# The first MoE of a fused transformer step: two of its four token groups computed sparsely, with rows sorted by expert

## The chip, the cores and the metric

One core of one Trainium2 chip runs the whole program. The metric is the device time of one execution in microseconds. TensorE, VectorE (DVE in the rows), ScalarE (ACT) and GpSimd (POOL) each work through a list of instructions of their own in order; SyncE (SP) issues the loads and stores. They wait for each other on semaphores only.

## The reference

`x` is 16 tiles of 128 tokens by 128 features, `ctx` 16 tiles of 128 tokens by 96. Four layers add to `x`, each on a LayerNorm of it:

```python
x = x + xattn0(layernorm(x), ctx)   # one head of 128, softmax over the 128 context tokens of the same tile, bias on q, k, v
x = x + moe0(layernorm(x))          # 8 experts 128 -> 256 -> 128, relu, top 2 by softmax probability
x = x + xattn1(layernorm(x), ctx)   # 16 heads of 64, then an output projection
x = x + moe1(layernorm(x))          # gate is an MLP with selu, 8 experts 128 -> 512 -> 128, top 2
```

The part that changes is `moe0`:

```python
probs = softmax(xt @ Wg); topw, topi = top_k(probs, 2); topw /= sum(topw)
combine = sum(one_hot(topi, 8) * topw[..., None], axis=1)      # 8 weights per token, 6 of them zero
h = relu(einsum('nd,edf->enf', xt, W1)); y = einsum('enf,efd->end', h, W2)
out = einsum('ne,end->nd', combine, y)
```

It needs 2 of the 8 experts per token. All arithmetic is fp32, or a product of two-part float32r splits.

## The kernel before

Tokens stay in SBUF in `xs`, a tile per 128 tokens; `GT` = 4 tiles make a group, there are `G` = 4 groups. In the names A is the first attention, B the first MoE, C the second attention, D and E the second MoE.

Every group passes through all eight experts of the first MoE (dense). On TensorE an expert is `hidden(g, e)`: for both halves of its 256 hidden features three float32r matmuls of 512 tokens (high and low parts of xT and W1, `mm_parts`, line 457 in the rows as all of `mm`), and `output(g, e)`: 4 tiles by 2 halves of 128x128 fp32 matmuls, which show as 16 instructions `ps<-w,hid`. ScalarE applies `relu` to two banks (L970); VectorE adds each of the 4 tiles, weighted, to `xs` (L1271) and thereby releases the bank.

The order is written by hand. TensorE runs the next expert's `hidden` ahead of `output` of the current one. Between the experts of group g stand the steps of the attention of group g + 1: LayerNorm on VectorE (`moments`; the power -0.5 is GpSimd's `power`, L356; `scale`, L1167), transposes, q, k, v, scores, the exponential, transposes, attend, then the second LayerNorm, the gate's logits and the top-2 routing on VectorE. Three groups run in a hardware loop on each engine, the fourth behind it, with the second attention's first q (`first_q`) between its last two experts. GpSimd rounds and splits weights into two parts: `w1l` early, `wq1`, `wk1`, `wv1` around the end of the last group (`split_weights`, L393 and L394).

Ahead of the first group, in the head, TensorE also computes K and V of the second attention for the first two tiles (`first_k`, `first_v`), between the steps of group 0's attention. ScalarE rounds W1 to float32r there (L989, L991).

The second attention runs 16 bodies, one per tile, on all engines, in a hand-written order too; the second MoE follows, which gathers and scatters by matmuls with 0/1 matrices. SP issues all loads in one queue, the largest (W1, W2, 1 MB each) early, and the second MoE's 4 MB during the first MoE.

## Time and profile before

| | |
|---|---|
| time, median of 3 runs | 453.55 us (452.99 to 453.76) |
| profiled execution: time, span | 454.02 us, 452.3 us |
| granted TensorE clock, mean over the span | 0.981 |
| first expert starts; second attention's first scores | 29.2 us; 162.0 us |
| busy: TensorE, VectorE, ScalarE, GpSimd | 91%, 70%, 56%, 23% |

A row of a timeline gives the start, the duration, the engine, the source line and operation, output and inputs by the program's names, and how often it follows itself; brackets hold the idle time of the engine ahead of it and what ended it. PEld is TensorE's weight load, which overlaps with matmuls. Matmuls are pipelined, so the distance from start to start is their price, not their duration. A granted clock of 1.00 is 2.4 GHz, 0.5 is 1.2 GHz.

### The profile page before, as it was taken

What the parts mean: (1) busy time and instruction counts of PE and PEld (TensorE: products, weight loads), DVE (VectorE), ACT (ScalarE), POOL (GpSimd) and SP (SyncE); (2) the same over time, 40 slices, a digit from 0 to 9 for tenths busy, and PEclk for the clock granted to TensorE, in tenths of its full rate; (3) what the DMA queues carried; (4) which work ended last, traced back from release to release, by engine and by line L of the source; (5) the groups of instructions that cost most, each with busy time, mean ns of one, the idle gap of its engine ahead of it and who ended that gap; (6) DMA issues with size and microseconds to landing.
All of it is one profiled execution on the core that took longest, in us unless ns stands there. A gap on an engine that the chain in (4) does not pass through costs nothing.

```text
span 452.3 us, 10093 instructions
## 1 busy us (share of the span) xinstructions
PE 413.3 (91%) x3512; PEld 352.0 (78%) x3512; DVE 318.8 (70%) x941; ACT 251.4 (56%) x705; POOL 103.7 (23%) x185
## 2 busy tenths in 40 slices
PE   2989999999979979999999999999999898977797
PEld 1758998988979968888888888888888775757576
DVE  2355766676666467788888888888887786748664
ACT  1554443443424356688767678777678665840323
POOL 1440010010121541221324332233431126202200
PEclk9989999999989988999999999999999999999999
DMA  6910002700000000000000000000000000000003
GB/s 186 322 48 17 2 1 78 312 0 17 0 0 1 10 1 2 10 1 3 11 1 10 1 6 7 2 2 0 1 3 1 1 2 2 1 1 0 1 2 94
DMA packets 8410, 13.16 MB, mean 29 GB/s; under 512 B 1288, under 2 KB 6768, under 8 KB 7856
## 3 DMA queue, kind: packets, MB, share of 16 engines
q1 hardware_dynamic: 8368, 12.61, 8.5%
q8 instruction: 25, 0.41, 0.4%
q14 instruction: 17, 0.14, 0.1%
HBM read 11.56 MB, written 1.05 MB: 28 GB/s over the span
## 4 chain that ended last, share of the span: by engine, by line
PE 54%; issue 25%; ACT 10%; DVE 8%; POOL 1%; DMA 1%; SPq 1%; POOLq 0%; DVEq 0%; ACTq 0%
PE ps L457 46%; ACT pb L1019 9%; PE ps L605 6%; DVE qk L1439 1%; DVE qk L1356 1%; DMA bv0r<-in_bv 1%; DVE xng L1167 1%; SPq L262 1%; DVE qT L1356 1%; ACT pb L1117 1%; POOL rstd L356 1%; DVE kT L1356 0%; DVE xs L1271 0%; PE ps L852 0%; PE ps L657 0%
## 5 line engine op out<-in xcount | busy, mean ns | idle before, releaser
L356 POOL TENSOR_TENSOR rstd<-var,neghalf 128x4 f32<-128x4 f32 x29 | 29.4, 1015 | 236.8 <-DVE var L1161 236.8
L1019 ACT ACTIVATE pb<-ps,nmax 128x128 f32<-128x128 f32 x256 | 78.8, 396 | 3.1 <-DVE nmax L1324 3.1
L457 PEld LDWEIGHTS ps<-w,hid 128*128 128x128 f32 x512 | 63.2, 195 | 3.3 <-issue 0.7
L457 PE MATMUL ps<-w,hid 128*128 128x128 f32 x512 | 63.8, 279 | 0.5 <-DVE xs L1271 0.5
L970 ACT ACTIVATE hid<-ps 128x512 f32<-128x512 f32 x64 | 37.9, 597 | 42.7 <-PE ps L457 39.9
L1271 DVE SCALAR_TENSOR_TENSOR xs<-ps,w,xs 128x128 f32 (+1 forms) x128 | 36.0, 344 | 28.0 <-PE ps L457 25.8
L1347 DVE TENSOR_TENSOR pb<-pb,psums 128x512 f32<-128x512 f32 x64 | 48.5, 758 | 2.2
L1324 DVE TENSOR_REDUCE nmax<-ps 128x4 f32<-128x512 f32 x64 | 41.2, 686 | 9.9 <-PE ps L457 9.9
L1011 ACT COPY pb<-ps 128x512 f32<-128x512 f32 x48 | 26.8, 590 | 31.1 <-PE ps L605 31.1
L605 PE MATMUL ps<-ident,pb 128*128 128x128 f32 x256 | 36.1, 284 | 0.5 <-DVE pb L1347 0.5
L457 PE MATMUL ps<-pb,v 128*64 128x128 f32 x512 | 35.2, 279 | 1.4 <-DVE pb L1331 1.4
L457 PEld LDWEIGHTS ps<-pb,v 128*64 128x64 f32 x512 | 27.5, 137 | 7.1 <-issue 3.4
L605 PEld LDWEIGHTS ps<-ident,pb 128*128 128x128 f32 x256 | 28.1, 143 | 5.4 <-DVE pb L1347 1.5
L1019 ACT ACTIVATION_READ_ACCUMULATOR pb<-ps,nmax 128x1 f32 x128 | 32.1, 251 | 0.0
L457 PE MATMUL ps<-wo,headsT 128*128 128x128 f32 x256 | 31.3, 275 | 0.7 <-issue 0.7
L457 PEld LDWEIGHTS ps<-wo,headsT 128*128 128x128 f32 x256 | 29.8, 192 | 0.9 <-issue 0.9
L457 PE MATMUL ps<-xTh,w1h 128*128 128x512 f32 x64 | 29.2, 456 | 0.2 <-DVE xTl L1249 0.2
L1336 DVE TENSOR_REDUCE psums<-pb 128x4 f32<-128x512 f32 x32 | 22.0, 686 | 8.0 <-ACT pb L1019 7.5
L1117 ACT COPY pb<-ps 128x1024 bf16<-128x1024 bf16 x8 | 7.6, 1022 | 34.0 <-PE ps L852 34.0
L457 PE MATMUL ps<-xTl,w1h 128*128 128x512 f32 x64 | 26.0, 406 | 0.0
L457 PE MATMUL ps<-xTh,w1l 128*128 128x512 f32 x64 | 25.8, 404 | 0.0
L457 PE MATMUL ps<-qk 64*128 64x128 f32 x256 | 19.5, 293 | 4.6 <-ACT pb L1019 4.6
(239 smaller groups left out, 876.4 us busy)
## 6 DMA issues: line engine op xcount, KB each, us to landing
w<-in_W SPq DMA_DIRECT2D x2, 1024.0 KB, 9.3
ewis<-in_ewi SPq DMA_DIRECT2D x1, 2048.0 KB
ewos<-in_ewo SPq DMA_DIRECT2D x1, 2048.0 KB
xs<-in_x SPq DMA_DIRECT2D x4, 256.0 KB, 11.3
out_x<-xs SPq DMA_DIRECT2D x4, 256.0 KB, 2.9
ctxg<-in_ctxT SPq DMA_DIRECT2D x4, 192.0 KB, 2.9
ctxg<-in_ctxT SPq DMA_DIRECT2D x7, 96.0 KB, 2.1
wq<-in_Wq SPq DMA_DIRECT2D x1, 512.0 KB, 8.9
```

What stands on the lines that cost most here:

```text
L356: pool.tensor_tensor(rstd[:], var[:], neghalf[:], ALU.pow).then_inc(sem("ln_rstd"), 1)
L457: return pe.matmul(dst, lhsT, rhs, start=start, stop=stop)
L605: last = pe.transpose(ps[4 + a][:, h, :], prob[2 * u + a][:, h, :], ident[:])
L970: last = act.activation(hidB[e % 2][f], ps[F0 * (e % 2) + f][:].rearrange("p t n -> p (t n)"), ACT.Relu)
L1011: act.copy(probT[2 * u + a][:], ps[4 + a][:]).then_inc(sem(f"C_pT{u}{a}"), 1)
L1019: last = act.activation(prob[2 * u + a][:, h, :], ps[2 + a][:, h, :], ACT.Exp, bias=nmax[2 * u + a][:, h:h + 1], accum_out=psums[2 * u + a ...
L1117: act.copy(pickT[:, GT * q:GT * (q + 1), :, :], bank).then_inc(sem("E_pickT"), 1)
L1271: last = dve.scalar_tensor_tensor(xt, ps[4 + e % 2][:, t:t + 1, :], tile(GT * g + t, w0)[:, 0, e:e + 1], xt, ALU.mult, ALU.add)
L1324: dve.tensor_reduce(nmax[2 * u + a][:], ps[2 + a][:], AX.X, ALU.max, negate=True)\
L1336: link(dve.tensor_reduce(psums[2 * u][:], prob[2 * u][:], AX.X, ALU.add))
L1347: dve.tensor_tensor(prob[k][:], prob[k][:], stretch(psums[k][:].unsqueeze(2), 2, P), ALU.mult)\
L1356: dve.tensor_scalar((kT, qT)[b % 2][(b // 2 + 1) % 2][:, 6:8, :, :], ps[1][:].rearrange("p (c j) n -> p c j n", j=2), (1.0, DH ** -0.5)[b ...
```

## The change

Groups 0 and 1 stay dense; groups 2 and 3 become sparse. Each token of the latter has two (token, expert) rows. For these VectorE computes slots: rows of one expert get consecutive places in a region of the DRAM buffer `xd` (`b_slots`, after ranks that TensorE counts with 0/1 matmuls, `b_rank`). GpSimd scatters the normalised rows there, one indirect DMA for each tile and choice, 16 in all. VectorE makes a list of the 128-row chunks that hold rows, at most 23, with their expert and place. SP loads each chunk, TensorE transposes it, multiplies by its expert's W1 (copied by VectorE to a fixed place) and W2 in fp32, ScalarE does relu and copies y out of PSUM, and SP stores it to `yd`. The second attention's LayerNorm of a tile of groups 2 and 3 needs its MoE result: GpSimd gathers two rows per token back, and VectorE adds them, weighted, 8 tiles in the bodies of the second attention.

Besides: the loops are written out; the attention of groups 0 and 1 runs ahead of the first expert, with banks and buffers of its own for odd groups; `first_k` and `first_v` move behind the last dense expert; the maximum of the first attention goes into the exponential as a bias, with its sum (four instructions a group); V's bias is added to `xs` by GpSimd (`pre_bias`); the scaling of the LayerNorms of groups 2 and 3 moves from VectorE to ScalarE (`a_scale`), with the factors from GpSimd (`power_act`); V's copy moves to ScalarE; `hidden` uses two PSUM banks instead of four; the load of the second MoE's weights moves behind the context loads of the second attention.

```diff
+DENSE = G // 2
+PT = (G - DENSE) * GT
+CH = 2 * PT + E8 - 1
+REGION = PT + 1
...
+FETCH = 8
...
+            _, ends = nc.values_load_multi_w_load_instructions(
+                tails[0:1, :], engines=[mybir.EngineType.SP], min_val=0, max_val=(ROOM - 1) * P,
+                skip_runtime_bounds_check_because=listed)
+            for r in ends:
+                sp.dma_start(xrows[bass.ds(r, P), :], zeros[:]).then_inc(sem("X_tail"), 16)
+            sp.wait_ge(sem("X_lists"), 2)
+            at = []
+            for c in range(0, CH, FETCH):
+                at += nc.values_load_multi_w_load_instructions(
+                    chunk_r[0:1, c:min(c + FETCH, CH)], engines=[mybir.EngineType.SP], min_val=0, max_val=ROOM - 1,
+                    skip_runtime_bounds_check_because=listed)[1]
...
+            sp.wait_ge(sem("X_tail"), 16 * (1 + E8))
+            for g in range(DENSE, G):
+                sp.wait_ge(sem(f"X_sc{g % 2}"), 16 * 2 * GT)
+            sp.wait_ge(sem("B_h"), F0 * E8 * DENSE)
...
+            def load_chunks(i):
+                wait(sp, "X_tr", 2 * (i - NX + 1))
+                for c in range(2 * i, min(2 * i + 2, CH)):
+                    sp.dma_start(xload[i % NX][:, c % 2, :], xd[bass.ds(at[c], 1), :, :].rearrange("a p d -> p (a d)"))\
+                        .then_inc(sem(f"X_in{i % NX}"), 16)
...
+            pairs = (CH + 1) // 2
+            for i in range(NX - 1):
+                load_chunks(i)
+            for i in range(pairs):
+                if i + NX - 1 < pairs:
+                    load_chunks(i + NX - 1)
+                store_chunks(i)
...
+            def scatter(g):
+                pool.wait_ge(sem("X_slots"), g - DENSE + 1)
+                for t in range(GT):
+                    for k in range(2):
+                        pool.indirect_dma_start(xrows, bass.IndirectOffsetOnAxis(ap=slots[:, GT * g + t, k:k + 1], axis=0),
+                                                xng[g % 2][:, t, :], None).then_inc(sem(f"X_sc{g % 2}"), 16)
...
+            def gather_back(b):
...
+                wait(pool, "C_back", b - DENSE * GT - 1)
+                for k in range(2):
+                    pool.indirect_dma_start(gathered[b % 2][:, k, :], None, yd.rearrange("c p d -> (c p) d"),
+                                            bass.IndirectOffsetOnAxis(ap=yslots[:, b, k:k + 1], axis=0))\
+                        .then_inc(sem(f"C_in{b % 2}"), 16)
...
+            def power_act(n, i):
+                pool.wait_ge(sem("ln_var"), n + 1)
+                chain.link(pool.tensor_tensor(rstdA[:, i, :], var[:], neghalf[:], ALU.pow))
+                chain.link(pool.tensor_tensor(shiftA[:, i, :], mv[:, :, 0], rstdA[:, i, :], ALU.mult))
+                pool.tensor_tensor(shiftA[:, i, :], zero4[:], shiftA[:, i, :], ALU.subtract).then_inc(sem("ln_rstd"), 1)
...
+            power(3)
+            dispatch_constants()
+            for i in range(2):
+                power_act(4 + i, i)
+                pre_bias(DENSE + i)
+            for i in range(2):
+                power_act(6 + i, i)
+                scatter(DENSE + i)
...
+            pool.wait_ge(sem("C_first"), 4)
+            for i in range(2):
+                pool.wait_ge(sem(f"X_sc{i}"), 16 * 2 * GT)
+            pool.wait_ge(sem("X_tail"), 16 * (1 + E8))
+            split_weights(wq1[:], wqh[:], wql[:], "C_w")
             for n in range(B + 5):
                 power(first + n)
+                if DENSE * GT <= n + 2 < B:
+                    gather_back(n + 2)
                 if n < B:
...
+            def transpose_chunk(c):
+                pe.wait_ge(sem(f"X_in{c // 2 % NX}"), 32 * (c // 2 // NX + 1) if c < CH - 1 else 32 * (c // 2 // NX) + 16)
...
+                wait(pe, "X_xT", c)
+                pe.transpose(ps[3][:, 0, :], xload[c // 2 % NX][:, c % 2, :], ident[:]).then_inc(sem("X_tr"), 1)
+            def hidden_chunk(c):
+                pe.wait_ge(sem("X_xT"), c + 1)
+                pe.wait_ge(sem("X_w1"), c + 1)
+                wait(pe, "X_relu", c - 1)
+                for f in range(F0):
+                    last = mm(ps[c % 2][:, f, :], w1c[c % 2][:, f, :], xTc[c % 2][:])
+                last.then_inc(sem("X_h"), 1)
...
+            def output_chunk(c):
+                if c % FETCH == 0:
+                    of_chunk.extend(nc.values_load_multi_w_load_instructions(
+                        chunk_e[0:1, c:min(c + FETCH, CH)], engines=[mybir.EngineType.PE], min_val=0, max_val=E8 - 1,
+                        skip_runtime_bounds_check_because=listed)[1])
+                pe.wait_ge(sem("X_relu"), c + 1)
+                wait(pe, "X_yout", c)
+                for f in range(F0):
+                    last = mm(ps[2][:, 0, :], hTc[c % 2][:, f, :], w2[:, bass.ds(of_chunk[c], 1), f, :],
+                              start=f == 0, stop=f == F0 - 1)
+                last.then_inc(sem("X_y"), 1)
...
             a_project_k(0)
             a_project_qv(0)
             a_scores(0)
+            a_project_k(1)
+            a_transpose(0)
+            a_project_qv(1)
+            a_attend(0)
+            a_scores(1)
+            a_transpose(1)
+            a_attend(1)
+            b_transpose(0)
+            b_logits(0)
...
+            hidden(0)
+            steps = {0: a_project_k, 1: a_project_qv, 2: a_scores, 3: a_transpose, 4: a_attend, 6: b_transpose, 7: b_logits,
+                     9: b_rank}
+            for E in range(DENSE * E8):
+                if E + 1 < DENSE * E8:
+                    hidden(E + 1)
+                output(E)
+                if E in steps:
...
+                if E == 0:
+                    b_transpose(1)
+                if E == 1:
+                    b_logits(1)
...
+                if E == 5:
+                    a_scores(3)
...
+                if E == 10:
+                    b_transpose(3)
+                if E == 11:
+                    b_logits(3)
+                if E == 13:
+                    b_rank(3)
...
+            pe.wait_ge(sem("B_y_out"), DENSE * E8)
+            pe.wait_ge(sem("X_slots"), 1)
+            for i in range(4):
+                first_k(i)
+            for b in range(2):
+                first_v(b)
+            pe.wait_ge(sem("X_lists"), 2)
+            transpose_chunk(0)
+            transpose_chunk(1)
+            hidden_chunk(0)
+            for c in range(CH):
+                if c + 2 < CH:
+                    transpose_chunk(c + 2)
+                if c + 1 < CH:
+                    hidden_chunk(c + 1)
+                output_chunk(c)
+                if c == 15:
+                    first_x()
...
+            a_exp(1)
+            a_copy_pT(1)
+            b_copy_xT(0)
+            b_copy_xTh(0)
+            b_exp(0)
+            for E in range(DENSE * E8):
+                relu(E)
+                if E == 0:
+                    a_scale(2)
+                if E == 1:
...
+                    b_copy_xTh(1)
+                    b_copy_xT(2)
+                    a_exp(3)
+                if E == 8:
+                    b_exp(2)
+                    a_copy_pT(3)
+                if E == 10:
+                    a_scale(G + 1)
+                if E == 11:
...
+                if E == 12:
+                    b_exp(3)
             for i in range(4):
-                act.wait_ge(sem("C_k_first"), i + 1)
-                act.copy(kT[0][:, 2 * i:2 * i + 2, :, :], ps[i][:].rearrange("p (c j) n -> p c j n", j=2))\
-                    .then_inc(sem("C_k_first_out"), 1)
+                first_k(i)
...
-                experts(g, g + 1)
+                first_v(b)
+            for c in range(CH):
+                act.wait_ge(sem("X_h"), c + 1)
+                wait(act, "X_y", c - 1)
+                act.activation(hTc[c % 2], ps[c % 2][:, 0:F0, :], ACT.Relu).then_inc(sem("X_relu"), 1)
+                act.wait_ge(sem("X_y"), c + 1)
+                if c % 2 == 0:
+                    wait(act, f"X_st{c // 2 % 2}", 16 * (c // 4))
+                act.copy(yc[c // 2 % 2][:, c % 2, :], ps[2][:, 0, :]).then_inc(sem("X_yout"), 1)
...
+            def copy_w1(c):
...
+                wait(dve, "X_h", c - 1)
+                dve.tensor_copy(w1c[c % 2][:].unsqueeze(1), w1[:, bass.ds(of_chunk[c], 1), :, :]).then_inc(sem("X_w1"), 1)
+            def copy_xT(c):
+                dve.wait_ge(sem("X_tr"), c + 1)
+                wait(dve, "X_h", c - 1)
+                dve.tensor_copy(xTc[c % 2][:], ps[3][:, 0, :]).then_inc(sem("X_xT"), 1)
...
+            dve.wait_ge(sem("a_in"), 16 * 8)
+            dve.tensor_scalar(bq0s[:], bq0c[:], P ** -0.5, None, ALU.mult).then_inc(sem("bias"), 1)
+            a_norm(1)
+            a_max(0)
+            a_max(1)
+            a_add(0)
+            b_norm(0)
+            b_split_xT(0)
+            a_add(1)
+            b_norm(1)
+            b_shift(0)
+            b_route_dense(0)
+            a_norm(2)
+            for E in range(DENSE * E8):
+                if E == E8 - 1:
+                    b_split_xT(1)
+                add_expert(E)
...
+                if E == 5:
+                    a_max(3)
+                if E == 7:
+                    b_shift(2)
+                if E == 8:
+                    b_route(2)
+                    a_add(3)
+                    b_norm(3)
+                if E == 9:
+                    b_slots(2)
+                if E == 11:
+                    b_shift(3)
+                if E == 12:
+                    b_route(3)
+                if E == 13:
+                    b_slots(3)
+                    list_chunks()
+                if E == 14:
+                    list_returns()
+            dve.wait_ge(sem("X_lists"), 2)
+            dve.wait_ge(sem("ln_rstd"), 2 * G)
+            for c in range(-2, CH):
+                if c + 2 < CH:
+                    copy_w1(c + 2)
+                    copy_xT(c + 2)
+                if c in (2, 5, 18):
+                    c_norm({2: 0, 5: 1, 18: 2}[c])
+                if c == 17:
+                    dve.wait_ge(sem("C_xT"), 2)
+                    xh, xl = xT2[0]
+                    dve.tensor_tensor(xl, ps[6][:, 0:2, :], xh.bitcast(F32), ALU.subtract).then_inc(sem("C_xl"), 2)
...
                 peak(b, 1)
                 tiles = norm_tiles(b)
+                if DENSE * GT <= b + 3 < B:
+                    combine(b + 3)
```

## Rows read from the trace of the kernel before

**Rows 1.** The page of the kernel before, part 1: busy us, share of the span, instructions.

```profile
PE 413.3 (91%) x3512; PEld 352.0 (78%) x3512; DVE 318.8 (70%) x941; ACT 251.4 (56%) x705; POOL 103.7 (23%) x185
```

**Rows 2.** Stages: stretch, its length, busy us of each engine (instructions), granted clock, DMA.

```profile
0.00:29.20 29.20, 18.63 (x72) 12.45 (x72) 9.94 (x37) 11.59 (x18) 10.41 (x26) 1.00 0.71 215
29.20:62.10 32.90, 32.87 (x216) 29.33 (x217) 20.93 (x96) 13.72 (x24) 2.02 (x2) 0.95 0.02 8
62.10:95.00 32.90, 32.34 (x226) 29.01 (x225) 22.37 (x101) 13.72 (x24) 2.02 (x2) 1.00 0.34 134
...
162.00:400.00 238.00, 224.27 (x2090) 189.41 (x2090) 191.43 (x438) 171.79 (x574) 68.93 (x127) 0.99 0.01 3
400.00:452.30 52.30, 41.10 (x477) 33.81 (x475) 33.06 (x100) 14.37 (x20) 5.32 (x14) 0.97 0.08 21
```

**Rows 3.** Timeline of TensorE: start, us, instructions; a slow stretch, then a fast one.

```profile
30.60 0.63 PE L457 MATMUL ps<-xTh,w1l 128*128 128x512 f32 x1
31.02 0.63 PE L457 MATMUL ps<-xTh,w1h 128*128 128x512 f32 x1
...
53.39 0.48 PE L457 MATMUL ps<-xTh,w1h 128*128 128x512 f32 x1
...
56.58 0.48 PE L457 MATMUL ps<-xTh,w1h 128*128 128x512 f32 x1
...
58.06 1.95 PE L457 MATMUL ps<-w,hid 128*128 128x128 f32 x16
59.85 0.60 PE L511 MATMUL ps<-ident,xng 128*128 128x128 f32 x4
```

**Rows 4.** Timeline of VectorE in the head of the kernel.

```profile
21.64 1.13 DVE L1225 SCALAR_TENSOR_TENSOR xs<-ps,ssum,xs 128x128 f32<-128x128 f32 x4 [1.81 <-PE ps L457]
22.80 0.87 DVE L1156 BATCH_NORM_STATS2 stats<-xs 128x6 f32<-128x128 f32 x4
23.71 0.38 DVE L1159 BATCH_NORM_AGGREGATE mv<-stats 128x2 f32<-128x6 f32 x4
...
25.43 1.12 DVE L1167 TENSOR_SCALAR xng<-xs,mv,rstd 128x128 f32<-128x128 f32 x4 [1.13 <-POOL rstd L356]
```

**Rows 5.** Groups of GpSimd's instructions by line and shape: busy us, mean ns, idle before.

```profile
L356 POOL TENSOR_TENSOR rstd<-var,neghalf 128x4 f32<-128x4 f32 x29 | 29.4, 1015 | 236.8 <-DVE var L1161 236.8
...
L427 POOL TENSOR_TENSOR some<-here 128x16 bf16<-128x16 bf16 x3 | 1.5, 508 | 26.8 <-DVE here L1431 26.8
...
L319 POOL MEMSET var<- 128x4 f32 x1 | 0.1, 103 | 0.0
```

**Rows 6.** The same groups for ScalarE.

```profile
L970 ACT ACTIVATE hid<-ps 128x512 f32<-128x512 f32 x64 | 37.9, 597 | 42.7 <-PE ps L457 39.9
...
L1031 ACT COPY xT_all<-ps 128x128 f32<-128x128 f32 x13 | 3.5, 266 | 8.6 <-PE ps L659 7.6 <-PE ps L657 1.0
...
L989 ACT CAST w1h<-w 128x1024 fp32r<-128x1024 f32 x1 | 1.0, 1034 | 0.0
...
L1026 ACT CAST xT<-ps 128x256 fp32r<-128x256 f32 x1 | 0.4, 372 | 1.5 <-PE ps L642 1.5
```

**Rows 7.** Timeline of SP's queue: the issue of one load.

```profile
1.85 0.42 SPq L262 DMA_DIRECT2D wk<-in_Wk  x1
```

**Rows 8.** DMA issues by line: times, KB each, us from issue to landing.

```profile
ctxg<-in_ctxT SPq DMA_DIRECT2D x7, 96.0 KB, 2.1
```

**Rows 9.** SP's load of one value into a register: ns, start us.

```profile
L308 SPq TENSOR_LOAD <-nchi x1: 465/465/465, 426.2 to 426.2; - x1
```

**Rows 10.** Groups of VectorE by shape: a split and a copy out of PSUM.

```profile
L1317 DVE TENSOR_TENSOR xTh<-ps,xTh 128x128 fp32r<-128x128 f32 x8 | 2.3, 282 | 0.0
...
L1496 DVE COPY xc<-ps 128x256 f32<-128x256 f32 x1 | 0.4, 426 | 0.9 <-PE ps L457 0.9
```

**Rows 11.** Timeline of all engines around the third group border.

```profile
123.71 3.98 DVE L1167 TENSOR_SCALAR xng<-xs,mv,rstd 128x128 f32 x4 [1.12 <-POOL rstd L356]
...
124.75 2.35 POOL L394 TENSOR_TENSOR wql<-wq,wqh 128x1024 fp32r<-128x1024 f32 x1
```

More of the change, by code:

```diff
@@ L189, in build, with words @@
         rest, rest_p = vA[:, 0:2, :], vA[:, 2, :]
+        def words(buffer, first, n):
+            return buffer[:].rearrange("p t e -> p (t e)")[:, first:first + n]
+        region = words(w_e, 0, E8)
+        steps128 = words(w_e, 16, E8)
+        chunk_no = words(w_e, 24, CH)
+        upto = words(w_e, 48, E8 * E8).rearrange("p (a e) -> p a e", a=E8)
+        slotf = words(topD, 0, 2 * B).rearrange("p (t k) -> p t k", k=2)
+        n_chunks, end_chunk, first_chunk, delta = (words(topD, 32 + E8 * i, E8) for i in range(4))
+        zsum = words(topD, 64, 2 * PT).rearrange("p (t k) -> p t k", k=2)
+        slots = words(topiD, 0, 2 * B).bitcast(I32).rearrange("p (t k) -> p t k", k=2)
+        yslots = words(topiD, 32, 2 * B).bitcast(I32).rearrange("p (t k) -> p t k", k=2)
+        chunk_e = words(topiD, 64, CH).bitcast(I32)
+        tails = words(topiD, 110, E8).bitcast(I32)
+        chunk_r = words(rank, 0, CH).bitcast(I32)
+        rk = words(rank, 96, GT * E8).rearrange("p (t e) -> p t e", e=E8)
+        chosen = is_k[:].rearrange("p k t e -> p (k t e)").rearrange("p (t k e) -> p t k e", t=B, k=2)
+        flat16 = rt16[:].rearrange("p k t e -> p (k t e)")
+        cex, cstart = more[:, 0:CH], more[:, CH:2 * CH]
+        xd = nc.dram_tensor("xd", (ROOM, P, P), F32, kind="Internal").ap()
+        xrows = xd.rearrange("c p d -> (c p) d")
+        yd = nc.dram_tensor("yd", (CH, P, P), F32, kind="Internal").ap()
+        listed = "the vector engine makes it from counts of rows and bounds it"
         ps = [stack.enter_context(nc.psum_tensor(f"ps{i}", [P, GT, P], F32)) for i in range(8)]
@@ L358, in _ @@
+            chain = Chain(pool, "pool")
             pool.wait_ge(sem("filled"), 2)
             power(0)
+            pre_bias(0)
+            power(1)
             for n in range(2):
@@ L510, in b_transpose @@
                 for t in range(GT):
[L511 removed]
+                    last = pe.transpose(banks_a(n)[1][:, t, :], xng[n % 2][:, t, :], ident[:])
                 last.then_inc(sem("B_tr"), 1)
@@ L536, in output @@
                 last.then_inc(sem("B_y"), 1)
-            def experts(g, n=None):
-                steps = {0: a_project_k, 1: a_project_qv, 2: a_scores, 3: a_transpose, 4: a_attend, 6: b_transpose}
-                b_logits(g)
-                hidden(g, 0)
-                for e in range(E8):
-                    if n is None and e == E8 - 2:
-                        first_x()
-                    if e + 1 < E8:
-                        hidden(g, e + 1)
-                    if n is None and e == E8 - 1:
-                        pe.wait_ge(sem("B_relu"), 2 + E8 * g + e)
-                        first_q()
-                    output(g, e)
-                    if n is not None and e in steps:
-                        steps[e](n)
@@ L636, in scores @@
                 last.then_inc(sem(f"C_s{u}"), 1)
-            def first_x():
-                pe.wait_ge(sem("C_ln"), 2)
-                for b in range(2):
-                    last = pe.transpose(ps[6][:, b, :], xn[b][:], ident[:])
-                last.then_inc(sem("C_xtr"), 2)
             def transpose_x(b):
@@ L732, in project_out @@
                 last.then_inc(sem("C_out"), 1)
-            experts(G - 1)
+            first_q()
             for b in range(B):
@@ new lines, in a_scale @@
+            def a_scale(n):
+                act.wait_ge(sem("ln_rstd"), (4 if n < G else 6) + n % 2 + 1)
+                i = n % 2
+                if n < G:
+                    act.wait_ge(sem("B_tr"), n - DENSE + 1)
+                else:
+                    act.wait_ge(sem("A_tr"), n - G + 1 + DENSE)
+                for t in range(GT):
+                    last = act.activation(xng[i][:, t, :], xs[:, GT * (DENSE + i) + t, :], ACT.Identity,
+                                          scale=rstdA[:, i, t:t + 1], bias=shiftA[:, i, t:t + 1])
+                last.then_inc(sem("A_ln" if n < G else "B_ln"), 1)
@@ L1282, in _ @@
-            dve.wait_ge(sem("x_in0"), 16)
-            a_norm(0)
-            dve.wait_ge(sem("a_in"), 16 * 6)
-            for step in (a_copy_v, a_shift, a_sum, a_add, b_split_xT):
-                step(0)
-            for g in range(1, G):
-                dve.wait_ge(sem(f"x_in{g}"), 16)
-            with dve.Fori(0, G - 1) as g:
-                chain.loop(g, 20)
-                experts(g, g + 1)
-            chain.end(G - 1)
-            dve.wait_ge(sem("const"), CONST)
+                dve.tensor_tensor(xTl[:], xTB(n), xTh[:].bitcast(F32), ALU.subtract).then_inc(sem("B_xTl"), 1)
```

548 lines of the change are left out of this document (359 added, 189 removed).

## The prediction

> **What bounds the kernel now.** The busy shares come first: TensorE is busy 91% of the span, so no other engine can be the bound over the whole [rows 1]. Cut by stage, the same holds inside the first MoE: each pass over a group takes 32.9 us and TensorE is busy for 32.87 and 32.34 us of it; VectorE has a third of its time free there [rows 2]. So TensorE instructions taken out of these passes shorten the kernel, as long as nobody else becomes late. The timeline of TensorE prices one dense expert: from one hidden layer's start to the next is 56.58 - 53.39 = 3.19 us, of which the 16 output matmuls take 1.79 (58.06 to 59.85) and the 6 hidden ones 1.40 [rows 3]. A group is 8 x 3.19 = 25.5 us of experts, and with 0.6 us idle the other 32.9 - 25.5 - 0.6 = 6.8 us are the attention and routing of the next group. The head of the kernel is no matmul stage: of 29.2 us TensorE is busy 18.6, and the end of it is a chain through VectorE, GpSimd and ScalarE [rows 2, 4]. The second attention starts at 162.0 (its first scores); all behind it, 290 us, stays nearly as it is. I therefore work out when it starts now.
>
> **Head.** Two attentions now run before the first expert, the 16 + 8 matmuls for the second layer's first K and V leave it. Following group 0: the first transposes wait for eight loads instead of six, 0.8 us later; its scores end at 17.6 and the maximum at 18.3; the exponentials, now four of 128x128, each with a sum to be read behind it (0.27 and a little more each [rows 6], 1.5), at 19.8. ScalarE then does group 1's copies of xT and K (0.6 each) and half of w1's rounding (1.0) before group 0's probabilities, 22.7, then q, v and the other half, 25.0 [rows 6]. VectorE has group 1's maximum (to 25.2) ahead of a_add(0): 1.35, statistics 0.87 + 0.38 and a short addition, power 1.02 on GpSimd and scaling 1.12 [rows 4, 5], to 30.4. With transposes and two copies (1.9) and xT's split (0.7) hidden(0) comes at 33.1 instead of 29.2. Then there is a new wait. ScalarE's list has b_exp(0) ahead of relu(0), and VectorE reaches b_shift(0) only after splitting xT, a_add(1) and the whole LayerNorm of group 1: 33.05 + 1.35 + 1.5 + 1.15 + 1.15 + 0.45 = 38.7. b_exp 0.25 and two relus of 0.6 [rows 6] follow, so hidden(1) starts at **40.4** (30.6 before), after some 6 us of idle TensorE. The attention of group 1 is done by then, which was 6.8 us of TensorE in a pass, so this alone costs 3 us net.
>
> **Dense experts.** Sixteen of them: 16 x 3.19 - 1.40 = 49.6 us; attention and routing of groups 2 and 3, 2 x 6.8 = 13.6; transposes, logits and rank counts on top about 2.0. Together 65.2, to 105.6. After an idle the granted clock is at its lower level for a while: the hidden matmuls from 30.60 on are issued 0.43 us apart instead of 0.235, at 1.2 instead of 2.4 GHz [rows 3]. Eight such cost 8 x 0.195 = 1.6 us, with the tail 1.7: to 107.3.
>
> **The scatters.** This is the term I trust least and that decides. GpSimd issues, in this order: the power of group 2's second norm, 8 scatters of group 2, the power of group 3's second norm (power_act(7)), 8 scatters of group 3. scatter(2) waits for b_slots(2), which VectorE reaches after expert 9. Counted from the end of output(8): expert sum 1.13, routing 2.4, a_add(3) 1.35, moments 1.5, the next expert sum 1.13, slots 1.0, so 8.6 us. Behind the 8 scatters stand power 1.02 and two small operations at about 0.45 each [rows 5], then ScalarE's a_scale with four 128x128 at 0.27 [rows 6]: 3.2 us. TensorE is at b_transpose(3), which waits for all this, at 7.6 us (0.8 attend, 0.4 rank, 2 x 3.19). The stall is 8.6 + 8c + 3.2 - 7.6 = 4.2 + 8c, where c is how long one indirect DMA of 128 rows holds GpSimd. No row shows one. Below it lies 0.10 us, the cheapest GpSimd instruction (or 0.42, the issue of a DMA on SP's queue); above it 2.1 us, the time to landing of a small load, if GpSimd were held till then [rows 5, 7, 8]. Such a DMA has 128 row addresses worked out in software, so I take the nearest small software operation, the power, **1.02**: the stall is **12.4 us**. ScalarE is the one that stands still (a_scale heads its queue at expert 10), so relu(11) and with it everything of TensorE is late; VectorE only waits. A stall of that length brings the slow spell once more, 1.7. The last dense output ends at 107.3 + 12.4 + 1.7 = 121.4 = T.
>
> The Trainium skill (DMA: Bandwidth & Descriptors, Latency and other measured facts) gives about 1 us until the first byte of a DMA that GpSimd's software issues; if that were c, the stall would be 12.2 us by estimate.
>
> **From dense to sparse.** b_slots(3) is through at T - 3.4. Then 8 x 1.02 = 8.2 of issue, 2.1 landing, 2.1 for the first chunk load behind it [rows 8]: T + 9.0. SP's own work (8 zero stores at 0.42, list loads at 0.47 [rows 7, 9]) fits inside if one load brings eight entries. TensorE covers most of it with the moved K and V: expert sum 1.1, then 16 matmuls K and 8 V, 7.2 us at full clock, to T + 8.3. The sparse part starts at 130.4.
>
> **Sparse experts.** Per chunk TensorE has one transpose 0.12, four 128-row fp32 matmuls at 0.22: 1.0 us. But the chain is longer: output(c) 0.5, ScalarE's copy of y 0.27, its relu 128x256 0.37 and gaps, as both stand in one queue in this order [rows 6]: **1.25 us**. VectorE's two copies, 0.43 + 0.28, fit under it [rows 10]. Filling 2.1, 22 x 1.25 = 27.5. On top: three LayerNorms on VectorE's queue, which go through GpSimd, 0.6 each above what the two-chunk lead hides; three list loads of 0.5 on TensorE. And GpSimd's three weight splits run here. In the trace four xng scalings that else take 1.12 us took 3.98 beside the split of wq (2.35 for its second half) [rows 4, 11]: VectorE's SBUF copy of w1 will wait in the same way. I take 0.7 per split above the lead, 2.1 (between 0, all hidden, and 3 x 2.35 = 7.0). Sum 35.0, to 165.4. first_q 3.0, eviction and start 1.0: second attention at **169.4**, 7.4 us later than before.
>
> On that lock the Trainium skill (SBUF — State Buffer, Who interferes with whom) says that whoever of VectorE and GpSimd takes the shared pair first keeps it for the whole instruction, and that software descriptors are held up by it too; by that rule, taken at its worst for the splits, the time would be 467 by estimate. The trace agrees on the first half (3.98 us against 1.12).
>
> **Second attention.** 16 gathers on GpSimd, busy 69 of 238 us there, stay hidden; VectorE gets two 128x128 sums more (0.7 us) in 8 of 16 bodies. It is free 20% of the time there [rows 2], so I count 0.1 each: 0.8. Without that cover it would be 5.6.
>
> Sum: 7.4 + 0.8 = 8.2. The profiled execution had a span of 452.3 and a time of 454.02; 462.2 with it, and as it lies 0.5 above the median of the runs (453.55), **462 us**. Within 0.2% (0.9 us) nothing can be told from no change.
>
> **Rivals.** (A) *The issue is cheap, c about 0.10.* Stall 5.0 (7.4 less), no second slow spell (1.7), sparse start at T + 8.3 (0.7): 452.2, faster. It decides below c = 0.25. For it: GpSimd's memsets take 0.10. Against it: 128 addresses per DMA. 0.22. (B) *GpSimd is held until landing, c = 2.1*: stall 21.0, sparse start T + 17.6: 479. 0.07. (C) *The sparse part runs at the lower clock.* Each output 0.43 longer in the chain, 23 x 0.43 = 9.9: 472. For it: TensorE will be busy about 80% with a gap in each chunk. Against it: before, at 41.1 of 52.3 us busy, the tail had 0.97 of the clock [rows 2]. 0.12. (D) *The lists are loaded an entry at a time*: SP needs 27 more loads of 0.465 and starts the chunks at T + 16.8 (7.8 later), TensorE 20 more of 0.49, most in the chain (8): 478. 0.07. Something not seen: 0.07. That leaves 0.45 for the forecast, whose own range, c from 0.7 to 1.5 with the splits, is 458 to 470. To leave out no more than two in ten I go from A with 3 us below it to D: 449 to 478. Faster: A and a little more, 0.25; same 0.07; slower 0.68.
>
> **What would show it.** TensorE idle some 6 us near 35; an idle of about 12 us at expert 10, whose releaser is ScalarE's xng, that GpSimd's power, behind eight DMA issues of about 1 us; the first chunk transpose some 9 us after the last dense output, released by a DMA; chunks 1.25 us apart with ScalarE's relu as releaser; the second attention from its first scores to 400 at the same shares as before. I am wrong if the issues take a quarter of a microsecond, or if the power of group 3 is not behind them.

## The result: 471.9 us, 4.2% slower

| | before | after |
|---|---|---|
| median of 4 runs, us | 453.27 (451.20 to 453.76) | 471.86 (470.74 to 472.44) |
| ratio | | 1.042, 95% interval 1.038 to 1.046 |
| profiled execution, us (span) | 454.02 (452.3) | 470.74 (469.0) |
| mean granted clock | 0.981 | 0.956 |
| second attention's first scores, us | 162.0 | 181.2 |

The page of the kernel after the change, its part 1, answers to [rows 1]:

```profile
PE 397.3 (85%) x3387; PEld 334.5 (71%) x3387; DVE 301.8 (64%) x899; ACT 254.1 (54%) x765; POOL 143.1 (31%) x236
```

TensorE has less to do and is busy for less of a longer span. The stages (stretch, length, busy us of TensorE, its weight loads, VectorE, ScalarE, GpSimd, granted clock, DMA) show where; they answer to [rows 2]:

```profile
29.90:36.40 6.50, 2.90 (x6) 1.80 (x6) 4.90 (x31) 1.20 (x3) 1.98 (x8) 0.74 0.13 36
36.40:90.90 54.50, 50.81 (x342) 44.79 (x342) 28.21 (x143) 25.81 (x63) 6.81 (x11) 0.97 0.04 10
90.90:105.50 14.60, 0.00 (x1) 0.00 (x0) 1.81 (x8) 1.66 (x5) 9.41 (x11) 0.63 0.11 36
105.50:125.07 19.57, 19.52 (x132) 17.71 (x132) 9.34 (x49) 6.11 (x12) 2.17 (x3) 0.84 0.02 5
125.07:137.20 12.13, 8.64 (x24) 5.76 (x25) 3.52 (x15) 4.10 (x7) 8.53 (x8) 0.86 0.35 103
137.20:177.40 40.20, 32.22 (x211) 27.95 (x209) 18.48 (x59) 13.39 (x47) 12.74 (x13) 0.92 0.23 65
```

hidden(0) to hidden(1); dense experts up to the stall; the stall, in which TensorE does nothing at all; the rest of the dense experts; the way to the first chunk; the 23 chunks. The stall on the timeline (start, us, engine, line, tile, idle before it and its releaser):

```profile
92.09 1.24 POOL L498 DMA_INDIRECT xd<-xng,topiD  x1 [22.57 <-DVE topiD L1604]
93.64 0.96 POOL L498 DMA_INDIRECT xd<-xng,topiD  x1 [0.31 <-issue]
...
101.22 0.95 POOL L498 DMA_INDIRECT xd<-xng,topiD  x1 [0.30 <-issue]
102.19 1.06 POOL L516 TENSOR_TENSOR rstdA<-var,neghalf 128x4 f32<-128x4 f32 x1
103.33 0.20 POOL L517 TENSOR_TENSOR shiftA<-mv,rstdA 128x4 f32<-128x4 f32 x1
103.61 0.20 POOL L518 TENSOR_TENSOR shiftA<-zero,shiftA 128x4 f32<-128x4 f32 x1
103.84 1.65 ACT L1249 ACTIVATE xng<-xs,shiftA,rstdA 128x128 f32<-128x128 f32 x4 [16.97 <-POOL shiftA L518]
105.55 1.12 PE L696 MATMUL ps<-ident,xng 128*128 128x128 f32 x4 [14.64 <-ACT xng L1249]
...
107.10 0.63 PE L641 MATMUL ps<-xTl,w1h 128*128 128x512 f32 x1
107.53 0.63 PE L641 MATMUL ps<-xTh,w1l 128*128 128x512 f32 x1
```

Read it from below. TensorE waits 14.64 us for ScalarE's scaling, ScalarE 16.97 us for two tiny GpSimd operations, and they stand behind a power whose input (`var`) VectorE had ready at 89.8. In between lie eight scatters, 1.26 us apart: 0.96 busy and 0.30 until the next (the first one 1.24 and 0.31). Behind the idle the matmuls are issued 0.43 us apart, at the lower clock.

### The profile page after: what moved, and what is told of

It reads as the page before. It is cut to its first block, busy times and chain, and to the rows that moved or that the text cites. A ratio compares the mean times of both kernels' runs of the same rounds, so it can differ in the third digit from the quotient of the medians.

```text
span 469.0 us, 9834 instructions
## 1 busy us (share of the span) xinstructions
PE 397.3 (85%) x3387; PEld 334.5 (71%) x3387; DVE 301.8 (64%) x899; ACT 254.1 (54%) x765; POOL 143.1 (31%) x236
## 4 chain that ended last, share of the span: by engine, by line
PE 63%; ACT 12%; DVE 11%; issue 8%; POOL 3%; SPq 1%; DMA 1%; DVEq 0%; ACTq 0%
PE ps L641 54%; ACT pb L1353 8%; PE ps L874 6%; POOL xd L498 2%; POOL rstd L476 1%; DVE qk L1883 1%; ACT xng L1249 1%; DVE qk L1799 1%; DVE stats L1485 1%; DVE xs L1675 1%; SPq L336 1%; DMA bv0r<-in_bv 1%; ACT hid L1332 1%; PE ps L747 1%; DVE qT L1799 1%
## 5 line engine op out<-in xcount | busy, mean ns | idle before, releaser
L476 POOL TENSOR_TENSOR rstd<-var,neghalf 128x4 f32<-128x4 f32 x25 | 25.6, 1026 | 154.4 <-DVE var L1490 154.4
L641 PE MATMUL ps<-w,hid 128*128 128x128 f32 (+1 forms) x348 | 50.0, 292 | 4.3 <-ACT hid L1332 3.5
L641 PEld LDWEIGHTS ps<-w,hid 128*128 128x128 f32 x348 | 46.1, 203 | 9.0 <-issue 7.5
L1675 DVE SCALAR_TENSOR_TENSOR xs<-ps,w,xs 128x128 f32<-128x128 f32 x64 | 18.0, 344 | 45.5 <-PE ps L641 45.4
L1790 DVE TENSOR_TENSOR pb<-pb,psums 128x512 f32<-128x512 f32 x64 | 45.1, 704 | 2.2
L498 POOL DMA_INDIRECT xd<-xng,topiD x16 | 15.7, 980 | 45.3 <-DVE topiD L1604 41.1
L1257 ACT ACTIVATE hid<-ps 128x512 f32<-128x512 f32 x32 | 17.3, 594 | 12.7 <-PE ps L641 12.7
L641 PEld LDWEIGHTS ps<-qk 64*128 64x128 f32 x256 | 15.8, 187 | 7.8 <-issue 6.8
L641 PE MATMUL ps<-kT,qT 64*128 64x128 f32 x256 | 18.6, 284 | 3.0 <-ACT pb L1353 3.0
```

Source lines behind the costliest of these rows:

```text
L476: pool.tensor_tensor(rstd[:], var[:], neghalf[:], ALU.pow).then_inc(sem("ln_rstd"), 1)
L498: pool.indirect_dma_start(xrows, bass.IndirectOffsetOnAxis(ap=slots[:, GT * g + t, k:k + 1], axis=0), xng[g % 2][:, t, :], None).then_inc( ...
L641: return pe.matmul(dst, lhsT, rhs, start=start, stop=stop)
L1257: last = act.activation(hidB[E % 2][f], ps[f][:].rearrange("p t n -> p (t n)"), ACT.Relu)
L1675: last = dve.scalar_tensor_tensor(xt, ps[4 + E % 2][:, t:t + 1, :], w0[:, GT * g + t, e:e + 1], xt, ALU.mult, ALU.add)
L1790: dve.tensor_tensor(prob[k][:], prob[k][:], stretch(psums[k][:].unsqueeze(2), 2, P), ALU.mult)\
```

## Experiments

Four changed the new kernel at one place each, two built on the best of them, two put the pieces together, and one prices the scatter. Times are medians; "before" was run beside them (453.5 to 454.0). "The changed kernel" is the one of the result above (471.9 us).

**Both powers ahead of the scatters.**

```diff
             for i in range(2):
                 power_act(6 + i, i)
+            for i in range(2):
                 scatter(DENSE + i)
```

> GpSimd issues both powers (power_act(6), power_act(7)) ahead of both groups' scatters; nothing else moves. Theory Q (the stall at expert 10 is GpSimd's queue order, 8 scatters ahead of group 3's power): var of group 3 is there at 89.8, the power and its two small operations are through at 91.4, ScalarE's scaling at 93.1, TensorE comes at 90.9, so its idle falls from 14.6 to about 2 us and most of the slow spell behind it (1.5) goes too: 14 us less, 457 to 458 us. The scatters of group 3 still start behind b_slots(3) and stay under K and V. Rival L (the late part is VectorE's or ScalarE's own work, or the scatters' stall comes back ahead of the first chunk, since GpSimd is then 2 us from the end of scatter(2) when scatter(3) is wanted): idle moves to the front of the sparse part, less than 5 us gained, 467 us or more.

Measured: 460.5 us, 1.015 of before [1.011, 1.020], 11.4 us less than the changed kernel.

```profile
89.98 1.01 POOL L516 TENSOR_TENSOR rstdA<-var,neghalf 128x4 f32<-128x4 f32 x1 [20.35 <-DVE var L1491]
91.58 1.65 ACT L1250 ACTIVATE xng<-xs,shiftA,rstdA 128x128 f32<-128x128 f32 x4 [4.62 <-POOL shiftA L518]
92.18 1.24 POOL L498 DMA_INDIRECT xd<-xng,topiD  x1 [0.63 <-DVE topiD L1605]
93.28 0.88 PE L697 MATMUL ps<-ident,xng 128*128 128x128 f32 x4 [2.30 <-ACT xng L1250]
```

The idle is 2.30 us; the scatters start as before and hold nobody. The second attention's first scores come at 168.2 instead of 181.2. Theory Q stands: the place of three instructions was worth 12.3 us of idle. The 14 us expected (457 to 458) were not reached, since the spell at the lower clock, of which most was expected to go with the idle (1.5 us), stayed: the transposes took 0.88, the next matmuls were 0.43 apart up to 97.

**Each scatter twice.**

```diff
                         pool.indirect_dma_start(xrows, ...slots[:, GT * g + t, k:k + 1]..., xng[g % 2][:, t, :], None)
+                        pool.indirect_dma_start(x2rows, ...slots[:, GT * g + t, k:k + 1]..., xng[g % 2][:, t, :], None)
```

> Each of the 16 scatters is issued twice, the second time to a DRAM buffer that nobody reads. Theory Q (one indirect DMA holds GpSimd for 1.26 us, issue gap included): 8 more ahead of group 3's power, idle at b_transpose(3) 14.6 + 10.1 = 24.7 us; behind it scatter(3) takes 20 us from b_slots(3) and now lies 4 to 7 us beyond the end of K and V: 486 to 490 us. Rival P (the first one's cost is set by a fixed start of the queue, or issues overlap with transfers): under 5 us more in the stall, below 480. Rival B (GpSimd is bound by the transfers, so doubled bytes double each one's time): 1.26 grows to over 2 us, above 500.

Measured: 489.8 us (two runs), span 488.4.

```profile
111.64 0.96 POOL L501 DMA_INDIRECT xe<-xng,topiD  x1 [0.30 <-issue]
115.97 1.11 PE L699 MATMUL ps<-ident,xng 128*128 128x128 f32 x4 [24.77 <-ACT xng L1252]
156.31 0.45 PE L750 MATMUL ps<-ident,xload 128*128 128x128 f32 x1 [7.43 <-issue]
```

The stall grew by 10.13 us, so 1.27 per DMA, and twice the bytes made none of them longer (0.95 to 0.97 us). Group 3's doubled scatters no longer fit under K and V (7.43 us idle ahead of the first chunk). This is what theory Q said, with its number; rivals P and B are out.

**Each scatter twice, the second with 32 rows.**

```diff
-  ap=slots[:, GT * g + t, k:k + 1] ... xng[g % 2][:, t, :]
+  ap=slots[0:32, GT * g + t, k:k + 1] ... xng[g % 2][0:32, t, :]
```

> As the kernel with each scatter issued twice, but each second one (to a DRAM buffer that nobody reads) carries 32 rows instead of 128. Theory F (an indirect DMA costs GpSimd a nearly fixed time, the software's start): the extra ones are still 0.8 to 0.96 us busy and the idle at b_transpose(3) stays near 24.7 us. Rival R (the time goes by rows, 128 addresses worked out one after the other): the extra ones take about a quarter, 0.25 us, and the idle is 14.6 + 8 x 0.55 = 19 us, 480 us or less.

Measured, one run: 490.0 us.

```profile
93.66 0.88 POOL L501 DMA_INDIRECT xe<-xng,topiD  x1 [0.30 <-issue]
94.84 0.98 POOL L499 DMA_INDIRECT xd<-xng,topiD  x1 [0.31 <-issue]
...
115.01 1.12 PE L699 MATMUL ps<-ident,xng 128*128 128x128 f32 x4 [24.08 <-ACT xng L1252]
```

32 rows cost 0.86 to 0.88 us of GpSimd, 128 rows 0.96 to 0.98. Between 32 and 128 rows the price is nearly all per instruction: three quarters fewer rows save a tenth. This is theory F. The whole time shows nothing of the tenth (490.0 us against 489.8): it is one run, at a mean granted clock of 0.923 against 0.930.

**Relu ahead of the copy of y.**

```diff
+            relu_chunk(0)
             for c in range(CH):
-                act.wait_ge(sem("X_h"), c + 1)
-                wait(act, "X_y", c - 1)
-                act.activation(hTc[c % 2], ps[c % 2][:, 0:F0, :], ACT.Relu).then_inc(sem("X_relu"), 1)
+                if c + 1 < CH:
+                    relu_chunk(c + 1)
                 act.wait_ge(sem("X_y"), c + 1)
...
-                    last = mm(ps[2][:, 0, :], hTc[c % 2]...
+                    last = mm(ps[2 + 2 * (c % 2)][:, 0, :], hTc[c % 2]...
```

> In the sparse part ScalarE does the relu of chunk c+1 ahead of the copy of y(c), and y lies in two PSUM banks by turns. Theory S (the 1.45 us of a chunk are the chain output 0.74, copy of y, relu 0.39 and 0.15 of waiting): chunks then follow each other at TensorE's own 1.15 to 1.2 us, 22 x 0.27 = 6 us less, of which the stalls by weight splits and LayerNorms take back some: 466 us. Rival V (VectorE's two copies and the transposes' single bank, or the clock, are the next bound at once): 1.35 us or more a chunk, less than 2.5 us gained. Rival C (more idle is left where the splits stall VectorE, since nothing else changes there, and the lower clock lasts longer): no gain, 471.

Measured: 466.7 us, 5.2 less than the changed kernel. The regular chunk of the changed kernel and, below, of this one:

```profile
141.29 0.71 PE L641 MATMUL ps<-w,hid 128*128 x4 [0.19 <-ACT hid L1332]
142.03 0.27 ACT L1336 COPY hid<-ps 128x128 f32<-128x128 f32 x1 [0.90 <-PE ps L641]
142.19 0.39 ACT L1332 ACTIVATE hid<-ps 128x256 f32<-128x256 f32 x1
142.73 0.71 PE L641 MATMUL ps<-w,hid 128*128 x4 [0.18 <-ACT hid L1332]
```

```profile
141.60 0.61 PE L641 MATMUL ps<-w,hid 128*128 x4
142.60 0.61 PE L641 MATMUL ps<-w,hid 128*128 x4
143.61 0.61 PE L641 MATMUL ps<-w,hid 128*128 x4
...
151.09 0.45 PE L747 MATMUL ps<-ident,xload 128*128 128x128 f32 x1 [2.52 <-DVE xTc L1658]
162.83 0.33 PE L747 MATMUL ps<-ident,xload 128*128 128x128 f32 x1 [1.14 <-DMA xload<-xd]
```

The chain went through output (0.74 to the copy's start), the copy, the relu behind it in ScalarE's queue: 1.44 us. Without it the chunks follow each other at 1.00, with no idle of TensorE between them; 1.15 to 1.2 had been expected. Of 22 x 0.44 = 9.7 us only 4.3 arrived (the part took 35.9 instead of 40.2). The waits for VectorE behind the first and the third LayerNorm grew from 0.20 and 0.19 us to 1.09 and 1.13, one chunk waited 1.14 for its load, and the three chunks at the lower clock still took about 2 us each. At the split the two waits together stayed as they were, 2.76 us (2.52 + 0.24) instead of 2.81 (1.64 + 1.17). Theory S holds for the chain; where VectorE or a load is late, that is the next bound at once.

**Weight splits in four slices.**

```diff
-                chain.link(pool.tensor_copy(hi, raw))
-                pool.tensor_tensor(lo, raw, hi.bitcast(F32), ALU.subtract).then_inc(sem(done), 1)
+                for c in range(0, PAIRS, 2):
+                    some = slice(c, c + 2)
+                    chain.link(pool.tensor_copy(hi[:, some, :], raw[:, some, :]))
+                    last = pool.tensor_tensor(lo[:, some, :], raw[:, some, :], hi[:, some, :].bitcast(F32), ALU.subtract)
...
+                last.then_inc(sem(done), 1)
```

> GpSimd's three weight splits are done in four slices of two chunks each, so that no single instruction is longer than about 0.6 us. Theory K (VectorE's w1 copies took 1.18 and 2.30 us because each waits until GpSimd's whole instruction, 1.03 and 2.34 us, is over): the copies take 0.6 to 0.9 at most, TensorE's idle of 1.64 and 1.17 near 151 falls below 0.5 in sum, and without it the slow spell from 153.3 to 159.3 (3 chunks at 1.95) goes: 3 to 4 us less, 468 us. Rival K2 (the loss is the total time of GpSimd's split, not its longest instruction: VectorE gets one copy in between each slice at best and the same 3.4 us are lost in smaller pieces): same time within 1 us, and the slow spell stays.

Measured: 468.6 us, 3.3 less. VectorE's copies of w1 beside GpSimd's split of wk, first in the changed kernel, then sliced:

```profile
149.34 1.18 DVE L1647 COPY w1c<-w 128x256 f32 x1 [0.47 <-issue]
150.44 0.28 DVE L1652 COPY xTc<-ps 128x128 f32<-128x128 f32 x1
150.45 2.34 POOL L573 TENSOR_TENSOR wkl<-wk,wkh 96x1024 fp32r<-96x1024 f32 x1
150.64 2.30 DVE L1647 COPY w1c<-w 128x256 f32 x1
150.87 0.30 PE L747 MATMUL ps<-ident,xload 128*128 128x128 f32 x1 [1.64 <-DVE xTc L1652]
153.29 0.45 PE L747 MATMUL ps<-ident,xload 128*128 128x128 f32 x1 [1.17 <-DVE xTc L1652]
```

```profile
150.93 0.72 POOL L575 TENSOR_TENSOR wkl<-wk,wkh 96x256 fp32r<-96x256 f32 x1
151.12 0.68 DVE L1652 COPY w1c<-w 128x256 f32 x1
151.34 0.30 PE L752 MATMUL ps<-ident,xload 128*128 128x128 f32 x1 [1.00 <-DVE xTc L1657]
```

Unheld, this copy takes 0.29. It waits out whichever GpSimd instruction is running, and the copy that reads PSUM doesn't: with slices it took 0.28 at 151.72, beside a GpSimd instruction from 151.72 to 152.11. One idle of 1.00 is left where less than 0.5 was expected, the three chunks at 1.95 us behind 153.3 are gone, and the part takes 36.5 us. This is theory K. The Trainium skill (SBUF — State Buffer, Who interferes with whom) says that the holder of the shared port pair keeps it for its whole instruction; 2.30 beside 2.34 us and 0.68 beside 0.72 agree.

**Head order**, on top of the powers first:

```diff
             b_split_xT(0)
+            b_shift(0)
             a_add(1)
             b_norm(1)
-            b_shift(0)
-            b_route_dense(0)
             a_norm(2)
+            b_route_dense(0)
```

> On top of the kernel with both powers first: VectorE does b_shift(0) right behind xT's split, ahead of a_add(1) and b_norm(1), and a_norm(2) ahead of b_route_dense(0). Theory H (TensorE's 3.6 us before hidden(1) are ScalarE's b_exp(0) waiting for VectorE's b_shift(0), and its 1.7 us near 43 are a_norm(2) standing behind the routing): hidden(1) starts at 33.9 instead of 36.4, the first transposes of group 2 at about 40.4 instead of 43.1, all later dense work 2.7 us earlier: a span of 454 and 457.8 us. Rival: the gain at hidden(1) is only handed on to the next stall (output(0)'s sum, the scaling of group 2), which stays where it was: under 0.7 us gained.

Measured: 455.2 us, 1.004 of before [1.001, 1.006].

```profile
34.37 0.80 PE L642 MATMUL ps<-xTh,w1h 128*128 128x512 f32 x1 [1.18 <-ACT hid L1258]
40.42 0.66 PE L660 MATMUL ps<-ident,xng 128*128 128x128 f32 x4 [1.22 <-ACT xng L1250]
90.52 0.66 PE L697 MATMUL ps<-ident,xng 128*128 128x128 f32 x4 [2.29 <-ACT xng L1250]
```

Theory H: 2.8 us are still there at expert 10 (90.5 against 93.3) and at the second attention's first scores (165.4 against 168.2). The spans of the two traces differ by 1.8 only, since the first body of the second attention fell into a slow spell of TensorE here (its second scores took 1.62 us instead of 1.16). The medians differ by 5.3: the trace with the powers first is the fastest of its four runs, this one the slowest of ten. The rows show 2.8 us; for more than that no row is known.

**Lists late**, on top of the powers first (`count_chunks` is the first two operations of `list_chunks`):

```diff
                 if E == 13:
                     b_slots(3)
-                    list_chunks()
-                if E == 14:
-                    list_returns()
+                    count_chunks()
+            list_chunks()
+            list_returns()
...
-            for i in range(4):
+            for i in (2, 3, 0, 1):
+                if i == 0:
+                    pe.wait_ge(sem("B_y_out"), DENSE * E8)
                 first_k(i)
```

> On top of the kernel with both powers first: of the chunk lists VectorE makes only the two counts behind b_slots(3); the rest and the return lists stand behind the last two expert sums, and the moved K products begin in the two banks that no expert sum holds (2, 3, 0, 1). Theory V (the 3.5 us of idle TensorE ahead of K are VectorE's list work ahead of the sums of experts 14 and 15, and the lower clock of K comes from that idle): K starts at once behind the last outputs, at the higher clock, and ends some 6 us earlier; the first chunk then waits for the scatters of group 3 and its load, 108.8 + 10.1 + 1.4 + 2.1 = 122.4 instead of 124.9: 2.5 us less, 458 us. Rival M (the list work is only moved: SP gets the chunk list later, and its loads are what the first chunk waits for): first chunk at 125 or later, no gain.

Measured: 458.8 us (457.4 to 460.4), against 460.5 (458.5 to 461.8) with the powers first alone. The runs overlap, and of the two profiled spans this one is the longer, 457.3 against 456.8.

```profile
122.99 0.45 PE L748 MATMUL ps<-ident,xload 128*128 128x128 f32 x1 [4.27 <-issue]
```

K no longer waits 3.5 us and takes 3.6 instead of 6.5, and the first chunk comes at 123.0 instead of 124.9. So theory V is right on the wait and rival M is out, with the limit that V named: the idle moved to the first chunk, which now waits for group 3's scatters. Of the 1.9 us the first scores keep 0.8 (167.5 instead of 168.2), and that the time falls is not shown.

**Together** (powers, head, lists, relu, slices), and **together with the LayerNorms cut in two**:

```diff
-                if c in (2, 5, 18):
-                    c_norm({2: 0, 5: 1, 18: 2}[c])
+                if c in (1, 4, 17):
+                    moments(...)
+                if c in (3, 6, 19):
+                    scale(...)
```

> Powers first, head order, late lists, relu ahead of y with two banks, and sliced weight splits together. If the terms add: 456.8 us of span - 2.7 (head) - 2.5 (lists) - 4.3 (relu first) - 3.7 (slices) = 443.6, so some 447 us, 1.5% below the kernel before the change. If they overlap (relu first and slices both shorten the same sparse part, and the first chunk hangs on the scatters, which start no earlier than the routing of group 3): 449 to 451.

> The combined kernel, and the three single LayerNorms of the sparse part cut in two: statistics one chunk earlier, scaling one chunk later, so that VectorE doesn't stand in them for GpSimd's power (1.16 us each). Theory: the idle of about 1.1 us of TensorE behind each goes: 1.5 to 3 us less than the combined kernel. Rival (chunks in flight hide it already): same within 0.5 us.

Measured: 447.4 us, 0.989 of before [0.984, 0.993], and 446.0, 0.983 [0.976, 0.989]. Both are faster than both kernels, by 1.1 and 1.7% of the one before. The stages of the last (dense up to the stall's place, what is left of that stall and the rest of the dense, K and V to the first chunk, chunks):

```profile
35.78:91.40 55.62, 50.74 (x342) 44.52 (x342) 30.06 (x157) 25.80 (x63) 9.07 (x20) 0.97 0.05 14
91.40:111.00 19.60, 17.00 (x135) 15.62 (x135) 9.82 (x52) 7.65 (x16) 10.75 (x14) 1.00 0.10 34
110.68:122.05 11.37, 7.06 (x27) 4.41 (x25) 5.00 (x20) 4.68 (x8) 8.04 (x11) 0.93 0.35 105
122.05:151.17 29.12, 26.88 (x209) 25.77 (x210) 16.33 (x59) 14.92 (x46) 14.55 (x24) 0.91 0.34 92
```

The terms nearly add: the sum had been 443.6 us of span, and the first one measured 445.4, so 11.4 of 13.2 us. Cutting the LayerNorms took the chunks from 33.9 to 29.1 us in the traces, more than the 1.5 to 3 expected: three waits for VectorE of 1.09, 1.88 and 1.13 us are gone, and one of 1.26 for a chunk's load is new. In this trace hidden(1) came 1.7 us later than in the other, so that the spans differ by 2.3 (443.1 against 445.4); the two medians lie 1.5 apart and their intervals overlap. Left over are 4.3 us ahead of the first chunk: group 3's last scatter is through at 117.85, its data has landed and SP's loads go out at 119.42, the first transpose is at 122.05.

## Why the prediction was right in its direction and too small in size

It forecast 8.2 us more span and measured 16.7. That the change costs time, with the scatters' stall as the largest wait, was right; what failed are three terms of the sum, each too short. The dense part (81.0, measured 88.7) was built from expert times of a steady pass with every idle but one at nothing, where 3.7 us stood, and with 1.02 us for an indirect DMA that costs 1.26. The way to the first chunk (9.0, measured 12.1) left out the list arithmetic ahead of K. The chunk cycle (1.25) measured 1.44. Together they were 16.0 us too short. That the whole missed by only 8.5 is luck: the head and the second attention were 7.3 us too long, for reasons that the forecast did not have. 471.9 us lies inside the stated range, 449 to 478, whose ends rivals A and D set, and neither occurred; it lies outside the forecast's own, 458 to 470. Its own steps:

| step | forecast | measured |
|---|---|---|
| hidden(1) starts | 40.4 | 36.4 |
| from there to the last dense output | 81.0 | 88.7 |
| of it the stall at expert 10 | 12.4 | 14.6 |
| last output to first chunk | 9.0 | 12.1 |
| 23 chunks | 35.0 | 40.2 |
| to the first scores of the second attention | 4.0 | 3.8 |
| all behind them | 291.1 | 287.8 |
| span | 460.5 | 469.0 |

**Head, 4.0 us too late.** hidden(0) came at 29.9, not 33.1, and 3.1 of these 3.2 us were there ahead of group 1's work: group 0's maximum was through at 15.2, not 18.3. The forecast had added 0.8 to the times of before. But the first transposes came at 7.95 (8.18 before), and ScalarE no longer loads a table between them and the copy of their result, as it did before:

```profile
9.36 1.28 ACT L940 ACT_TABLE_LOAD   x1 [9.36 <-PE ps L475]
```

In the changed kernel the same load stands at 0.79, when ScalarE has nothing else to do, and the copy behind it at 9.07 instead of 10.65; the scores then took 1.07 us instead of 1.92. From hidden(0) to hidden(1) it was 6.5 us, not 7.3, with 3.59 of idle instead of 6 (the terms of 40.4 add up to 40.1). The mechanism (b_exp(0) ahead of relu(0)) was right: with the head order this idle is 1.18.

**Dense part, 7.7 too short.** The stall's chain was right link by link; c was mis-sized, 1.26 us a DMA instead of 1.02, because busy time is not spacing: 0.96 busy, near the guess, and 0.30 of issue on top, so 8 x 0.24 = 1.9 of the 2.2. The Trainium skill (DMA: Bandwidth & Descriptors, Latency and other measured facts) has about 1 us to the first byte of such a DMA, and the sum by it gave 12.2 us. The busy time of 0.96 us lies near that figure, which is one for another stretch of the DMA; the distance between two, 1.26, is what counted. The larger miss was 3.7 us of idle that the sum didn't have:

```profile
43.09 0.66 PE L659 MATMUL ps<-ident,xng 128*128 128x128 f32 x4 [1.66 <-ACT xng L1249]
75.58 0.50 PE L641 MATMUL ps<-xTh,w1h 128*128 128x512 f32 x1 [1.51 <-DVE xTl L1578]
```

and 0.51 at 59.0. The first is group 2's scaling, which waits for a_norm(2) behind the whole routing of group 0; the second is xT's split of group 1, which stands behind an expert sum on VectorE (73.67 to 74.79). The sum multiplied expert times from a steady pass [rows 3] and took only the one wait that it had looked for. The second slow spell cost some 2.9 instead of 1.7: six matmuls 1.2, the outputs 1.2 (2.98 instead of 1.79), the transposes 0.5.

**To the first chunk, 3.1 too short.** It let K start 1.1 us behind the last output; it started 3.5 behind, and at the lower clock (5.4 us for its 16 matmuls, 3.6 where it follows at once). The list arithmetic, 17 VectorE instructions of 0.16 to 0.35 us, was in no sum, and it stood ahead of the two expert sums that K's banks wait for. The step that the forecast did watch, the scatters' landing, was itself 1.8 us late (SP's loads went out at 133.74, 8.7 behind the last output, not 6.9) and stayed hidden, since V ended at 137.20; so the first transpose stood behind V and not, as forecast, behind a DMA. Where K is early the scatters decide, as the lists late run shows.

**Chunks, 5.2 too short.** Nearly all of it is the cycle, 1.44 us instead of 1.25, times 22: 4.2. The sum took 0.5 us for the output where its end and ScalarE's pickup make 0.74. The extras on top of the cycle came to 5.4 us as summed, but by luck: the first and the third LayerNorm cost nothing, the splits of wq and wv held up no chunk, and 4.6 us stood in five chunks at wk's split, beside the second LayerNorm and with the three slow chunks behind it (11.75 us instead of 7.2).

**Second attention, 3.3 too long.** The 16 gathers cost nothing: every body from the second on takes 13.5 us before and after. The first one is 2.5 shorter. In the kernel before, VectorE was still adding the last dense expert and held behind a weight split when the first scores were there:

```profile
163.18 1.51 DVE L1398 TENSOR_SCALAR gbica<-gbic 128x4 f32<-128x4 f32 x1
164.81 1.27 DVE L1324 TENSOR_REDUCE nmax<-ps 128x4 f32<-128x512 f32 x2
168.20 2.08 PE L457 MATMUL ps<-qk 64*128 64x128 f32 x16 [2.22 <-ACT pb L1019]
```

```profile
185.81 1.18 PE L641 MATMUL ps<-qk 64*128 64x128 f32 x16 [1.83 <-ACT pb L1353]
```

The changed kernel (last row) has its maxima 1.2 us behind the scores instead of 2.8, and then 1.83 us of idle with the second scores at the higher clock.

Of the rivals, A was wrong by its premise (the DMA is not cheap, and the 32-row run shows that a quarter of the rows doesn't make it so), B and D didn't occur. C occurred in part: the chunks ran at 0.92 of the clock, and three of them at 1.95 us, behind the idle that the splits caused.

What stays open: how much of the new kernel's lower mean clock is the stalls' doing and how much the gaps in each chunk. Behind the same idle of 2.3 us at expert 10 the transposes took 0.88, 0.89 and 1.11 us in three of the kernels and 0.66 in two, in one of which the matmuls fell to the lower clock right behind; and behind the same 3.5 us ahead of K its 16 matmuls took 5.4, 6.5 and 7.0 us in three. Of the dense part's 7.7 us, 0.6 have no row.

## What to carry to other kernels

A slow instruction on a queue that is nearly idle still costs what stands behind it: list, for each one added, the next instruction of that queue whose input is already there, and put that one first (12.3 us here for three lines). Price a repeated instruction by the distance from start to start, not by its busy time, and a repeated chain by the pickup of the next engine; 0.19 us times 22 is half as much as the whole miss of 8.5. When parts of a fixed order are regrouped, walk through the whole queue of each engine: the small work that nobody counted lay ahead of what TensorE needed in two places, the lists ahead of K and the routing ahead of a LayerNorm.

## What the runs showed of the hardware

- An indirect DMA holds GpSimd for 0.96 us with 128 rows and 0.86 with 32, and the next one starts 1.26 and 1.17 us behind its start; the first of a row took 1.24 or 1.04 in the changed kernel. Its gathers back into SBUF were 1.13 us busy in the mean. Twice the scatters, of the same size, changed none of it.
- The last scatter's data had landed 1.5 us after its instruction ended (GpSimd's wait for it, lists late).
- VectorE's copy of 128x256 from SBUF takes 0.29 us, and about as long as GpSimd's instruction beside it (1.18, 2.30, sliced 0.52 to 0.85); its copy out of PSUM stayed at 0.28.
